# One eps step for all columns of a shared norm, instead of one for the rms columns and one for the layer-norm columns

## The chip, the cores and the metric

The kernel runs on one core of a Trainium2 chip. The metric is the device time of one execution in microseconds (us). In the text DVE is VectorE, ACT is ScalarE, PE is TensorE, POOL is GpSimd and SP is SyncE, which issues DMAs here.

## The reference

One layer, on x of 16 sequences x 512 tokens x 128 features, all in float32:

```
LN(v)  = (v - mean(v)) / sqrt(var(v) + 1e-5)             # layer norm
rms(v) = v * rsqrt(mean(v*v) + 1e-6) * weight
l2(v)  = v * rsqrt(sum(v*v) + 1e-6)                      # per head, 16 heads of 8

n    = rms(x)
q, k = l2(silu(n @ Wq)), l2(silu(n @ Wk)); v = silu(n @ Wv); beta = sigmoid(n @ Wb)
o    = delta_rule(q, k, v, beta)                         # a scan over 512 tokens, state 8x8 per head
h    = x + o @ Wo;  y = rms(h)
z    = LN(x + h + (silu(y @ Wg) * (y @ Wu)) @ Wd)        # F = 512
out  = LN(z + fp8_round(z / iscale) * iscale @ (W8 * wscale).T + bias)
```

Five quantities per token need the factor 1/sqrt(something + eps): head sums of q and k (eps 1e-6), x and h (1e-6), and the two layer norms (1e-5).

## The kernel before

**Staging.** The 512 tokens of a sequence are cut into 16 segments of 32 tokens. `every_iteration` runs s from -4 to 15 on each engine; iteration s does the scan of segment s, and beside it the other stages of the segments around it: projections of s+2, solve of s+1, read-out of s-1, gate and up products of s-2, the fp8 product of s-4, and so on. Text and code number the iterations by s. Every engine has its instructions in an order written out by hand, and semaphores tie them.

**The scan on DVE.** A segment is 8 chunks of 4 tokens. A chunk is 7 slots: `ws_prod` (product with the state), a reduce (`scan_bank`), `outer_bank` (outer product), and four updates of `states`. So an iteration has 56 slots, numbered from 0: slots 0, 7, 14 are `ws_prod`, 1, 8, 15 reduces, 2, 9, 16 outer products. `w_rows_in` copies rows at a few slots, `pair_sums` stands at slot 29, and the products `gated` with the SiLU gate at slots 36 and 39 (`GATED_SLOTS`). The first of them waits for ACT's gate tile (L724).

**The norm on DVE.** All factors of an iteration are computed together, in one tile of 144 columns: 128 for the head sums (q, k), 4 for x, 4 for h, 4 for z, 4 for r (the last layer norm). `sumsq` holds the sums, `radicand` the value under the root, and the factor `rs` comes from an integer seed and three Newton rounds of three instructions (`x`, `xyy`, `y`, L1199 to L1202). The steps are put one by one behind the slots in `NORM_SLOTS`. In iterations 3 to 15 there are 13 steps: `rms` (adds 1e-6 to the columns below COL_Z), `ln` (8 columns, (sum + D*1e-5) / D^3), `seed`, nine Newton steps, and `mean` (`nmean_rs` = -mean * rs). Iterations -3 to 2 have no `ln` and no `mean`: 11 steps. The first step waits for all sums (`ready`), among them the raw rows that SP's DMAs bring (`raw_in`); the seed waits for the readers of the old factors (`free`).

**Who waits for the norm.** `norm_end[s]` is the count after the last step. ACT waits for it before it scales y (`scale_y`), and, later in its order, w, yout, xn, and the sums of h, r and z; POOL waits for it in `prepare` (L1031). `norm_begun` (the first step) lets ACT and SP overwrite `sumsq`.

**Behind it.** ACT scales y; PE transposes it (`ps_g`, L397), ACT copies `yT`, PE does four pairs of gate and up products (L436, L437), ACT the SiLUs, two of them for POOL and two (L724) for DVE. POOL does `prepare`, the two gate products, `clip`, `solve`, and then the read-out product of the first half of the states (`qs_prod`, L299); the second half follows when the scan of the segment is done. PE sums these products (`ps_p`, L420) between the products for the next segments.

**Scales.** ACT squares x and h with `scale=RMS`, 1/sqrt(D), so that their sums are means; the head sums come from PE and are copied by ACT to `ssT`. DVE multiplies ln1 into Wq, Wk, Wv, Wb and ln2 into Wg, Wu once, at the start.

Of the kernel before, what the change touches and what calls it, by code (L numbers as in the profile page):

```python
# [22 lines left out]
P = 128  # L23
# [3 lines left out]
ALU = mybir.AluOpType  # L27
ACT = mybir.ActivationFunctionType
AX_X = mybir.AxisListType.X

RMS_EPS = 1e-6
LN_EPS = 1e-5
# [7 lines left out]
RSQRT_STEPS = ("x", "xyy", "y") * 3  # L40

NORM_SLOTS = (1, 2, 3, 4, 5, 7, 9, 10, 12, 13, 14, 15, 16)
EXPONENT_SLOT = 45
QUANT_OPS = 4
MOMENTS = ("z13", "r11", "r12", "z14", "z15", "r13", "r14", "r15")
# [6 lines left out]
def build(nc, x, Wq, Wk, Wv, Wb, Wo, ln1, ln2, Wg, Wu, Wd, W8, bias, iscale, wscale, out):  # L54
    NB, S, D = x.shape
# [14 lines left out]
    J = TOK // P  # L70
    R = P // T
    HALF = T // 2
    SCAN_OPS = 3 + C
    SEG_OPS = NCH * SCAN_OPS

# [7 lines left out]
    COL_X, COL_H, COL_Z, COL_R, COLS = (QK + i * J for i in range(5))  # L83
# [5 lines left out]
    with ctx:  # L89
# [17 lines left out]
        ln1c, ln2c = sb("ln1c", [P, 1]), sb("ln2c", [P, 1])  # L107
# [7 lines left out]
        sumsq, rs = sb("sumsq", [P, COLS]), sb("rs", [P, COLS])  # L115
        last_stats, last_moments_of = sb("last_stats", [P, 8, J, 6]), sb("last_moments", [P, 8, J, 2])
        last_rs, last_shift = sb("last_rs", [P, 8, J]), sb("last_shift", [P, 8, J])
        mean, nmean_rs = sb("mean", [P, 2 * J]), sb("nmean_rs", [P, 2 * J])
# [10 lines left out]
        ssT = sb("ssT", [P, TOK])  # L129
# [44 lines left out]
        ps_x = psum("ps_x")  # L174
# [16 lines left out]
        radicand = scan_bank[:, rad_at:newton_at]  # L191
# [13 lines left out]
        qkv_w_scaled, w_scaled = sem("qkv_w_scaled"), sem("w_scaled")  # L205
        const_ok, init_ok = sem("const_ok"), sem("init_ok")
        norm_ok = sem("norm_ok")
# [4 lines left out]
        sqT_ok, ssp_ok, ssT_ok = sem("sqT_ok"), sem("ssp_ok"), sem("ssT_ok")  # L212
# [48 lines left out]
        def norm_steps(name):  # L261

            lo, hi = norms[name]
            return ["rms"] * (lo < COL_Z) + ["ln"] * (hi > COL_Z) + ["seed"] \
                + [*RSQRT_STEPS] + ["mean"] * (hi > COL_Z)

        norm_end = {FIRST: 0}
        for name in norms:
# [423 lines left out]
        @block.scalar  # L692
        def _(sc):
            activation = nc.scalar.activation
            RMS = float(D) ** -0.5

            def tiles(func, dst, src, accum=None, bias_of=None, scale_of=None, scale=1.0):

# [188 lines left out]
            def body(s, par, pair_of, has):  # L887
                if has(2):
                    silu_projection(s + 2, 0)
                if has(2):  # L890
                    silu_projection(s + 2, 1)
                if has(2):
                    silu_projection(s + 2, 2)
                if has(2):
                    sc.wait_ge(qkv_ok, (s + 2) * 5 + 2)
                    wait(sc, ssp_ok, s + 2)
                    activation(sqT[:].rearrange("p n t -> p (n t)"), qkvT[:, 0:2, :].rearrange("p n t -> p (n t)"),
                               ACT.Square).then_inc(sqT_ok, 1)
                if has(2):
                    sc.wait_ge(proj_ok, (s + 2) * 4 + 4)  # L900
                    activation(betaT[:], projection_banks[3][0:H, :], ACT.Tanh, scale=0.5).then_inc(qkv_ok, 1)  # L901
                if has(-1):
                    copy_sums(s - 1, 0)
                if has(1):
                    n = s + 1
                    sc.wait_ge(raw_in, (n + 1) * LANE_DMAS)
                    wait(sc, scan_ok, done(s) * SEG_OPS)
                    wait(sc, u_ok, done(s))
                    for sl in range(SL):
                        last = activation(wu_rows[1 - par][:, :, sl, DK:2 * DK],  # L910
                                          raw[:, 2, sl, :, :].rearrange("p d t -> p t d"), ACT.Copy, scale=-1.0)
                    last.then_inc(v_ok, 1)
                if has(2):
                    sc.wait_ge(qkv_ok, (s + 2) * 5 + 4)
                    activation(betaT[:], betaT[:], ACT.Copy, scale=0.5, bias=0.5).then_inc(qkv_ok, 1)
                if has(2):
                    sc.wait_ge(ssp_ok, s + 3)
                    activation(ssT[P // 2:P, :], ps_x[P // 2:P, :], ACT.Copy).then_inc(ssT_ok, 1)
                if has(4):
                    wait(sc, norm_ok, norm_begun(s))  # L920
                    sc.wait_ge(x_in[par], (pair_of + 3) * (16 * R))
                    tiles(ACT.Square, xx, xa[par], accum=sumsq[:, COL_X:COL_X + J], scale=RMS).then_inc(ssx_ok, 1)
                if has(-2):
                    scale_y(s - 2, norm_end[s])
                if has(-4):
                    copy_xqT(s - 4)
                if has(-2):
                    copy_yT(s - 2)
                if has(-1):
                    copy_sums(s - 1, 1)  # L930
                if has(-3):
                    scale_w(s - 3, norm_end[s])
                if has(-2):
                    silu_gate(s - 2, 0)
                    silu_gate(s - 2, 1)
                if has(-3):
                    scale_xs(s - 3)
                if has(-5):
                    scale_yout(s - 5, norm_end[s])
                if has(-2):  # L940
                    silu_gate(s - 2, 2)
                if has(3):
                    sc.wait_ge(norm_ok, norm_end[s])
                    wait(sc, xtr_ok, s + 3)
                    tiles(ACT.Copy, xn, xa[1 - par], scale_of=rs_x).then_inc(xn_ok, 1)
                if has(-2):
                    silu_gate(s - 2, 3)
                if has(-1):
                    copy_h(s - 1, norm_end[s])
                if has(3):  # L950
                    sc.wait_ge(xtr_ok, s + 4)
                    wait(sc, proj_ok, (s + 3) * 4)
                    activation(xT[:], ps_x[:], ACT.Copy).then_inc(xT_ok, 1)
                if has(-4) and s < LAST:
                    mean_r(s - 4, norm_end[s])
                    variance_r(s - 4)
                if has(1):
                    n = s + 1
                    sc.wait_ge(solve_ok, (n + 1) * SOLVE_OPS)
                    activation(ws_prod[1 - par][:, :, :, :, DK], wu_rows[1 - par][:, :, :, DK:2 * DK],  # L960
                               ACT.Copy).then_inc(u_ok, 1)
                if has(-2) and s < LAST:
                    mean_z(s - 2, norm_end[s])
                    variance_z(s - 2)
# [197 lines left out]
        def _(dve):  # L1162
            V = nc.vector
# [5 lines left out]
            def scale_qkv_weights():  # L1169
                dve.wait_ge(qkv_w_in, QKV_WEIGHTS)  # L1170
                for w in (wq, wk, wv, wb):
                    V.tensor_scalar(w[:], w[:], ln1c[:, 0:1], None, ALU.mult).then_inc(qkv_w_scaled, 1)

            def scale_weights():
                dve.wait_ge(w_in, WEIGHTS)
                for w in (wg, wu):
                    V.tensor_scalar(w[:], w[:], ln2c[:, 0:1], None, ALU.mult).then_inc(w_scaled, 1)
                V.reciprocal(isc_inv[:], isc[:]).then_inc(w_scaled, 1)
                dve.wait_ge(w_scaled, 3)
                V.tensor_scalar(isc_round[:], isc_inv[:], ROUND, None, ALU.mult).then_inc(w_scaled, 1)  # L1180

                dve.wait_ge(w8_tr, 1)
                V.tensor_scalar(w8t[:], ps_z[:, 0:P], wsc[:, 0:1], isc[:, 0:1], ALU.mult,
                                ALU.mult).then_inc(w_scaled, 1)
                dve.wait_ge(w_scaled, 5)
                V.tensor_copy(w8part[0][:], w8t[:]).then_inc(w_scaled, 1)
                dve.wait_ge(w_scaled, 6)
                V.tensor_tensor(w8t[:], w8t[:], w8part[0][:], ALU.subtract).then_inc(w_scaled, 1)
                dve.wait_ge(w_scaled, 7)
                V.tensor_copy(w8part[1][:], w8t[:]).then_inc(w_scaled, 1)  # L1190
                dve.wait_ge(w_scaled, 8)
                V.tensor_tensor(w8part[2][:], w8t[:], w8part[1][:], ALU.subtract).then_inc(w_scaled, 1)
# [11 lines left out]
            def norm(name, i, ready, free):  # L1204

                lo, hi = norms[name]
# [3 lines left out]
                step, base = steps[i], norm_end[name] - len(steps)  # L1210
                if i == 0:
                    for signal, value in ready:
                        wait(dve, signal, value)
                if step == "rms":
                    c1 = min(hi, COL_Z)
                    V.tensor_scalar(radicand[:, lo:c1], sumsq[:, lo:c1], RMS_EPS, None, ALU.add).then_inc(norm_ok, 1)
                    return
                if step == "ln":
                    c0 = max(lo, COL_Z)
                    V.tensor_scalar(radicand[:, c0:hi], sumsq[:, c0:hi], D * LN_EPS, float(D) ** -3, ALU.add,  # L1220
                                    ALU.mult).then_inc(norm_ok, 1)
                    return
                dve.wait_ge(norm_ok, base + i)
# [8 lines left out]
                else:  # L1232
                    c0 = max(lo, COL_Z)
# [251 lines left out]
```

## Time and profile before

| | us |
|---|---|
| median of 3 runs | 634.0 (632.57 to 634.13) |
| profiled execution, device time | 638.79 |
| its span, first to last instruction | 637.1 |
| DVE busy in it | 538.9 (85%) |
| PE busy | 489.5 (77%) |
| POOL busy | 472.8 (74%) |
| ACT busy | 414.7 (65%) |

Busy times are of one profiled execution. The mean granted TensorE clock in it was 0.916 of full speed. An instruction's row has its start, its duration and, in brackets, how long its engine had been idle and who released it; durations of neighbours on DVE overlap, so what an instruction costs is seen from start to start.

### The profile page before, as it was taken

The page shows a single profiled execution, that of the slowest core. Times are in us where ns is not written, and L with a number is a line of the kernel's source. Part 1 is how long each engine was busy: PE and PEld are TensorE (multiplying, and loading weights), DVE is VectorE, ACT ScalarE, POOL GpSimd, SP SyncE. Part 2 cuts the span into 40 slices and gives each one's busy share as a digit, 9 for nine tenths or more (in the row PEclk, how much of TensorE's full clock was granted, in tenths as well). Part 3 has the DMA queues.
Part 4 walks back from the last instruction along what each step waited for, and adds up shares of the span by engine and source line. Part 5 has one row for each costly group of instructions (what it writes and reads, how often), then busy time and mean ns, then how long its engine had stood idle before and what let it go on. Part 6 is the DMA issues. An engine that isn't in the chain of part 4 may idle for free.

```text
span 637.1 us, 8918 instructions
## 1 busy us (share of the span) xinstructions
PE 489.5 (77%) x2121; PEld 304.3 (48%) x2121; DVE 538.9 (85%) x1451; ACT 414.7 (65%) x1283; POOL 472.8 (74%) x343
## 2 busy tenths in 40 slices
PE   2742454788779888888888888888889878789872
PEld 1210143555355555464555555555555454557541
DVE  3025999998899899989899999999999899987676
ACT  4544143456649788796969797979696748373573
POOL 1043768685798989798989898989898898946430
PEclk9777667799789999898999999999999889799996
DMA  4464505353533536261716262626253532021112
GB/s 124 61 124 100 116 1 91 87 90 89 89 90 66 113 59 136 52 142 28 149 37 114 67 122 74 122 74 113 65 98 81 94 86 61 7 52 32 17 34 50
DMA packets 205716, 51.07 MB, mean 80 GB/s; under 512 B 163168, under 2 KB 205408, under 8 KB 205664
## 3 DMA queue, kind: packets, MB, share of 16 engines
q1 hardware_dynamic: 205376, 50.37, 37.5%
q8 instruction: 17, 0.28, 0.2%
q14 instruction: 35, 0.29, 0.2%
q10 hardware_dynamic: 288, 0.13, 0.1%
HBM read 27.93 MB, written 22.54 MB: 79 GB/s over the span
## 4 chain that ended last, share of the span: by engine, by line
PE 39%; POOL 25%; DVE 17%; issue 10%; ACT 5%; SPq 1%; DMA 1%; POOLq 0%; ACTq 0%; DVEq 0%
PE ps_p L420 16%; POOL qs_prod L299 9%; POOL wu_rows L1066 7%; POOL solve_tmp L1063 7%; DVE states L1341 4%; PE ps_z L539 4%; PE ps_g L436 3%; DVE ws_prod L1325 3%; DVE outer_bank L1332 3%; PE ps_g L437 3%; PE ps_x L436 2%; DVE scan_bank L1330 2%; PE ps_p L437 2%; PE ps_h L539 2%; PE ps_g L397 2%
## 5 line engine op out<-in xcount | busy, mean ns | idle before, releaser
L420 PE MATMUL ps_p<-qs_prod,ident 128*128 128x256 f32 x496 | 125.0, 410 | 40.5 <-POOL qs_prod L299 39.2
L1341 DVE TENSOR_TENSOR states<-states,outer_bank 128x128 f32<-128x128 f32 x512 | 145.5, 284 | 11.1
L299 POOL TENSOR_TENSOR qs_prod<-states,qn_rows 128x2048 f32<-128x2048 f32 (+1 forms) x32 | 145.2, 4543 | 1.9 <-DVE states L1341 1.4
L420 PEld LDWEIGHTS ps_p<-qs_prod,ident 128*128 128x128 f32 x496 | 100.7, 206 | 74.6 <-POOL qs_prod L299 51.3
L1330 DVE TENSOR_REDUCE scan_bank<-ws_prod 128x64 f32<-128x576 f32 x128 | 97.1, 759 | 3.2
L1325 DVE TENSOR_TENSOR ws_prod<-scan_bank,states 128x512 f32<-128x512 f32 x128 | 88.4, 690 | 4.9
L1332 DVE TENSOR_TENSOR outer_bank<-scan_bank,kb_rows 128x512 f32<-128x512 f32 x128 | 89.0, 695 | 2.4
L1031 POOL TENSOR_TENSOR wu_rows<-raw,rs 128x512 f32<-128x512 f32 x16 | 23.2, 1451 | 83.0 <-DVE rs L1202 57.7
L1066 POOL TENSOR_TENSOR wu_rows<-wu_rows,solve_tmp 128x768 f32<-128x768 f32 (+2 forms) x48 | 61.0, 1271 | 3.8
L1088 POOL TENSOR_TENSOR act<-pool_gate,pool_up 128x512 f32<-128x512 f32 x30 | 38.3, 1276 | 27.5 <-ACT pool_up L721 21.4
L1063 POOL TENSOR_TENSOR solve_tmp<-pair,wu_rows 128x768 f32<-128x768 f32 (+2 forms) x48 | 51.5, 1072 | 7.2 <-DVE pair L1350 4.7
L570 PE MATMUL ps_z<-wd,act 128*128 128x128 f32 x448 | 53.2, 277 | 1.5 <-DVE act L1301 1.5
L570 PEld LDWEIGHTS ps_z<-wd,act 128*128 128x128 f32 x448 | 51.2, 192 | 2.1 <-DVE act L1301 2.0
L397 PE MATMUL ps_x<-ident,xn 128*128 128x128 f32 x64 | 11.9, 317 | 43.7 <-ACT xn L703 28.5
L703 ACT ACTIVATE y<-h,rs 128x128 f32<-128x128 f32 x64 | 20.4, 390 | 36.6 <-DVE nmean_rs L1234 26.6
L436 PE MATMUL ps_g<-yT,wg 128*128 128x512 f32 x60 | 34.8, 664 | 9.6 <-ACT yT L753 9.6
L901 ACT ACTIVATE betaT<-ps_x 16x512 f32<-16x512 f32 x16 | 9.4, 586 | 49.6 <-PE ps_x L535 49.6
L960 ACT ACTIVATE ws_prod<-wu_rows 128x512 f32<-128x512 f32 x16 | 18.3, 1144 | 34.8 <-POOL wu_rows L1066 34.8
L1050 POOL TENSOR_TENSOR pair_prod<-wu_rows,kb_rows 128x384 f32<-128x384 f32 (+2 forms) x48 | 33.4, 723 | 1.3
L437 PE MATMUL ps_g<-yT,wu 128*128 128x512 f32 x60 | 34.2, 654 | 0.0
L436 PE MATMUL ps_x<-yT,wg 128*128 128x512 f32 x60 | 32.5, 625 | 0.0
L397 PEld LDWEIGHTS ps_x<-ident,xn 128*128 128x128 f32 x64 | 8.0, 160 | 48.9 <-ACT xn L703 36.3
(190 smaller groups left out, 1156.6 us busy)
## 6 DMA issues: line engine op xcount, KB each, us to landing
d_qkv<-qkvT SPq DMA_DIRECT2D x48, 256.0 KB, 4.7
raw<-d_qkv SPq DMA_DIRECT2D x32, 384.0 KB, 3.9
xa<-in_L_attn_hidden_states SPq DMA_DIRECT2D x64, 64.0 KB, 2.8
xr<-in_L_attn_hidden_states SPq DMA_DIRECT2D x64, 64.0 KB, 2.2
d_o<-o_lane SPq DMA_DIRECT2D x16, 256.0 KB, 2.1
oT<-d_o SPq DMA_DIRECT2D x16, 256.0 KB, 3.4
out<-yout SPq DMA_DIRECT2D x60, 64.0 KB, 2.7
d_stat<-ssT SPq DMA_DIRECT2D x32, 32.0 KB, 1.9
```

The costliest lines, as they stand in the source:

```text
L299: return tensor_tensor(qs_prod[half][:, :, cols].rearrange("p k (t s v) -> p t s v k", s=SL, v=DK), states[:, t0:t0 + count].rearrange("p ...
L420: last = mm(ps_o, ident[:], qs_prod[half][:, k, :], start=(k == 0), stop=(k == DK - 1))
L436: mm(to_gate[:], wg[:, c * P:(c + 1) * P], yT[:], start=True, stop=True)
L437: mm(to_up[:], wu[:, c * P:(c + 1) * P], yT[:], start=True, stop=True).then_inc(gu_ok, 1)
L570: last = mm(ps_z[:, j * P:(j + 1) * P], act[:, c, j * P:(j + 1) * P], wd[:, c, :], start=False, stop=(j == J - 1 and c == FC - 1))
L1063: tt(tmp, coef.unsqueeze(4).broadcast_to(shape), wc[:, :, j:j + 1].broadcast_to(shape), ALU.mult).then_inc(solve_ok, 1)
L1066: tt(wc[:, :, j + 1:C], wc[:, :, j + 1:C], tmp, ALU.subtract).then_inc(solve_ok, 1)
L1088: tt(act[:, c, :], pool_gate[c][:], pool_up[c][:], ALU.mult).then_inc(pool_act_ok, 1)
L1325: V.tensor_tensor(ws_prod[par][:, t0:t0 + C, :, :, 0:DK], w_chunks[:, c % 2 * C:c % 2 * C + C].unsqueeze(3).broadcast_to([P, C, SL, DK, DK ...
L1330: V.tensor_reduce(nu, ws_prod[par][:, t0:t0 + C], AX_X, ALU.add).then_inc(scan_ok, 1)
L1332: V.tensor_tensor(outer.rearrange("p c (s v k) -> p c s v k", s=SL, v=DK), nu.unsqueeze(4).broadcast_to([P, C, SL, DK, DK]), kb_rows[par][ ...
L1341: V.tensor_tensor(states[:, t0 + i, :], states[:, (t0 + i - 1) % T, :], outer[:, i, :], ALU.subtract).then_inc(scan_ok, 1)
```

## The change

All 144 columns get the same first step, (sum + D * 1e-5) * D^-3, which is the one of the layer norms. To make it right for the others, their sums arrive in that scale: x and h are squared with `scale` sqrt(10), so that the result is rs = D / sqrt(10) times the wanted factor, and that factor goes into the weights that are scaled at the start; the head sums are multiplied by D^3 and shifted by a bias when ACT copies them. The steps `rms` and `ln` become one step `eps`, the last slot of `NORM_SLOTS` goes, and in iterations 3 to 15 the steps behind the first move one place forward in the list: the seed from slot 3 to 2, the first Newton step from 4 to 3, and so on, `mean` from 16 to 15.

```
-NORM_SLOTS = (1, 2, 3, 4, 5, 7, 9, 10, 12, 13, 14, 15, 16)
+NORM_SLOTS = (1, 2, 3, 4, 5, 7, 9, 10, 12, 13, 14, 15)
...
+    RMS_FACTOR = (LN_EPS / RMS_EPS) ** 0.5 / D
...
-            return ["rms"] * (lo < COL_Z) + ["ln"] * (hi > COL_Z) + ["seed"] \
-                + [*RSQRT_STEPS] + ["mean"] * (hi > COL_Z)
+            return ["eps", "seed", *RSQRT_STEPS] + ["mean"] * (hi > COL_Z)
...
-            RMS = float(D) ** -0.5
+            RMS = (LN_EPS / RMS_EPS) ** 0.5
...
-                    activation(ssT[P // 2:P, :], ps_x[P // 2:P, :], ACT.Copy).then_inc(ssT_ok, 1)
+                    activation(ssT[P // 2:P, :], ps_x[P // 2:P, :], ACT.Copy, scale=float(D) ** 3,
+                           bias=float(D) ** 3 * RMS_EPS - D * LN_EPS).then_inc(ssT_ok, 1)
...
-                    V.tensor_scalar(w[:], w[:], ln1c[:, 0:1], None, ALU.mult).then_inc(qkv_w_scaled, 1)
+                    V.tensor_scalar(w[:], w[:], ln1c[:, 0:1], RMS_FACTOR, ALU.mult, ALU.mult).then_inc(qkv_w_scaled, 1)
...
-                    V.tensor_scalar(w[:], w[:], ln2c[:, 0:1], None, ALU.mult).then_inc(w_scaled, 1)
+                    V.tensor_scalar(w[:], w[:], ln2c[:, 0:1], RMS_FACTOR, ALU.mult, ALU.mult).then_inc(w_scaled, 1)
...
-                if step == "rms":
-                    c1 = min(hi, COL_Z)
-                    V.tensor_scalar(radicand[:, lo:c1], sumsq[:, lo:c1], RMS_EPS, None, ALU.add).then_inc(norm_ok, 1)
-                    return
-                if step == "ln":
-                    c0 = max(lo, COL_Z)
-                    V.tensor_scalar(radicand[:, c0:hi], sumsq[:, c0:hi], D * LN_EPS, float(D) ** -3, ALU.add,
+                if step == "eps":
+                    V.tensor_scalar(radicand[:, lo:hi], sumsq[:, lo:hi], D * LN_EPS, float(D) ** -3, ALU.add,
                                     ALU.mult).then_inc(norm_ok, 1)
                     return
```

## Rows read from the trace of the kernel before

**Rows 1.** The page: span, and each engine's busy us (share of span) xinstructions.

```profile
span 637.1 us, 8918 instructions
...
PE 489.5 (77%) x2121; PEld 304.3 (48%) x2121; DVE 538.9 (85%) x1451; ACT 414.7 (65%) x1283; POOL 472.8 (74%) x343
```

**Rows 2.** List of waits: who waited for whom, total us, times, longest.

```profile
ACT y L703 <- DVE nmean_rs L1234: 26.6, 12, 3.8
...
DVE act L1301 <- ACT gate L724: 14.0, 15, 2.3
...
DVE scan_bank L1216 <- DMA raw<-d_qkv: 12.6, 3, 9.5
```

**Rows 3.** Timeline of DVE, iteration 8: start us, us, instruction, [idle before <-releaser].

```profile
319.78 0.76 DVE L1330 TENSOR_REDUCE scan_bank<-ws_prod 128x64 f32<-128x576 f32 x1
...
320.65 0.69 DVE L1332 TENSOR_TENSOR outer_bank<-scan_bank,kb_rows 128x512 f32<-128x512 f32 x1
321.25 0.16 DVE L1220 TENSOR_SCALAR scan_bank<-sumsq 128x8 f32<-128x8 f32 x1
321.37 0.29 DVE L1341 TENSOR_TENSOR states<-states,outer_bank 128x128 f32<-128x128 f32 x1
...
328.00 0.75 DVE L1330 TENSOR_REDUCE scan_bank<-ws_prod 128x64 f32<-128x576 f32 x1
328.66 0.29 DVE L1202 SCALAR_TENSOR_TENSOR rs<-scan_bank,rs 128x144 f32<-128x144 f32 x1
...
329.48 0.15 DVE L1234 SCALAR_TENSOR_TENSOR nmean_rs<-mean,rs 128x8 f32<-128x8 f32 x1
329.60 1.25 DVE L1341 TENSOR_TENSOR states<-states,outer_bank 128x128 f32<-128x128 f32 x4
```

**Rows 4.** Timeline of DVE, iteration 2, which has no `ln` step.

```profile
116.98 0.76 DVE L1330 TENSOR_REDUCE scan_bank<-ws_prod 128x64 f32<-128x576 f32 x1
...
125.13 0.75 DVE L1330 TENSOR_REDUCE scan_bank<-ws_prod 128x64 f32<-128x576 f32 x1
125.91 0.70 DVE L1332 TENSOR_TENSOR outer_bank<-scan_bank,kb_rows 128x512 f32<-128x512 f32 x1
126.65 1.25 DVE L1341 TENSOR_TENSOR states<-states,outer_bank 128x128 f32<-128x128 f32 x4
```

**Rows 5.** Timelines of ScalarE, POOL, PE and DVE, behind iteration 8's norm.

```profile
329.67 1.28 ACT L703 ACTIVATE y<-h,rs 128x128 f32<-128x128 f32 x4 [1.62 <-DVE nmean_rs L1234]
...
339.83 0.58 ACT L724 ACTIVATE gate<-ps_g 128x512 f32<-128x512 f32 x1
...
329.76 1.45 POOL L1031 TENSOR_TENSOR wu_rows<-raw,rs 128x512 f32<-128x512 f32 x1 [1.74 <-issue]
...
331.04 0.63 PE L397 MATMUL ps_g<-ident,y 128*128 128x128 f32 x4 [0.99 <-issue]
332.36 1.12 PE L436 MATMUL ps_g<-yT,wg 128*128 128x512 f32 x2 [0.69 <-ACT yT L753]
...
339.49 0.76 DVE L1330 TENSOR_REDUCE scan_bank<-ws_prod 128x64 f32<-128x576 f32 x1
340.44 0.69 DVE L1301 TENSOR_TENSOR act<-gate,ps_g 128x512 f32<-128x512 f32 x1 [0.19 <-ACT gate L724]
```

**Rows 6.** Timeline of POOL: the starts of `prepare` in iterations 7 and 9.

```profile
295.48 1.46 POOL L1031 TENSOR_TENSOR wu_rows<-raw,rs 128x512 f32<-128x512 f32 x1 [1.72 <-issue]
...
362.35 1.45 POOL L1031 TENSOR_TENSOR wu_rows<-raw,rs 128x512 f32<-128x512 f32 x1 [1.72 <-issue]
```

**Rows 7.** Iteration 7: DVE and PE; then a window: us, PE busy, clock, DMA.

```profile
307.85 0.69 DVE L1301 TENSOR_TENSOR act<-gate,ps_g 128x512 f32<-128x512 f32 x1 [1.90 <-ACT gate L724]
...
298.07 1.97 PE L436 MATMUL ps_g<-yT,wg 128*128 128x512 f32 x2 [0.69 <-ACT yT L753]
...
298.08:303.38 5.30, 5.30 (x9) 0.68 0.51 107
```

**Rows 8.** Timeline of PE, iteration 14, before the transposes of y.

```profile
528.34 0.63 PE L397 MATMUL ps_g<-ident,y 128*128 128x128 f32 x4 [0.53 <-issue]
```

## The prediction

> **What bounds the kernel now.** I read the page first. No engine is full: VectorE (DVE) is busy 538.9 us, TensorE (PE) 489.5 and GpSimd (POOL) 472.8 of 637.1 [rows 1]. So the answer is in the waits. The list of waits shows where the norm chain matters: in 12 of the 13 iterations that this change shortens, ScalarE's scale of y stands idle for the last norm instruction, `nmean_rs` (26.6 us in all), and DVE itself stands idle 15 times, 14.0 us in all, for the SiLU gate of ScalarE [rows 2]. This is a loop. DVE runs the norm in the gaps of the scan; its end releases ScalarE (y) and POOL (`prepare`); y goes through transposes, gate and up products and SiLU to the gate tile, for which DVE waits at slot 36; then DVE goes on to the next norm.
>
> The timelines of iteration 8 give the length of each leg. The norm ends at 329.48 + 0.15 = 329.63; ScalarE starts at 329.67, POOL at 329.76, after idling 1.62 and 1.74 us; PE idled 0.99 us before the transposes of y and 0.69 before the gate products; the gate tile is done at 339.83 + 0.58 = 340.41, and DVE starts at 340.44 [rows 3, 5]. From 329.63 to 340.41 nothing waits for anything else. POOL's starts give the period: 329.76 to 362.35 is 32.59 us. The iteration before that one took 34.28 [rows 5, 6], and its wait at slot 36 was 1.90 instead of 0.19 [rows 7]. The rows on PE say why: the same two idle stretches, but then the granted clock was 0.68 of full over the gate products (it fell from the 2.4 to the 1.2 GHz level), and they took 1.97 us for a pair that otherwise takes 1.12 [rows 5, 7]. Three iterations (6, 7, 13) are of this kind; seven (5, 8 to 12, 14) wait 0.18 or 0.19; iterations 3, 4 and 15 wait 1.63, 0.65 and 2.27, and the rest of the 14.0 us lies behind the loop.
>
> **Part 1: DVE's own time.** One instruction of 8 columns goes (0.16 us long), in 13 iterations. What it costs is read from starts: the outer product to the first state update takes 321.37 - 320.65 = 0.72 us with it between them [rows 3], and 126.65 - 125.91 = 0.74 where nothing is between them [rows 4]. The state update must wait for the outer product anyway; the removed instruction sits in that shadow. The section on fixed latency in the Trainium skill's page "VectorE: DVE Perf Modes" gives every Vector instruction a fixed term, 58 cycles plus one per column at 0.96 GHz. By it the sum for this part would be an estimate of 13 x 0.07 = 0.9 us more; the trace disagrees for this slot, as above, and the row decides.
>
> But the other eleven steps move. The seed takes slot 2, the last y step slot 14, and `nmean_rs` slot 15. Iteration 2 has no `ln` step and so already runs the first eleven at exactly these slots, at 136 columns instead of 144. From the reduce of slot 1 to the first state update after slot 16 it takes 126.65 - 116.98 = 9.67 us [rows 4]; iteration 8 takes 329.60 - 319.78 = 9.82 [rows 3]. Ten instructions of 8 more columns, at the 0.13 us by which 144 columns (0.29 us) take longer than 8 (0.16) [rows 3], give back 0.08; `nmean_rs` between the reduce and the outer product falls into a space of 0.78 [rows 4] and is hidden as the removed one was. So DVE gains 9.82 - 9.75 = 0.07, say 0.08 us per iteration; bounds 0 and 0.16.
>
> **Part 2: the norm's end.** Now it ends 329.63 - 319.78 = 9.85 us after that reduce. After: the reduce of slot 15 starts 125.13 - 116.98 = 8.15 us on [rows 4], plus 0.08 for width; `nmean_rs` follows a reduce after about 0.66 (328.00 to 328.66 in iteration 8) and lasts 0.15: 9.04. So everything that waits for the norm is released **0.81 us** earlier against the scan.
>
> **Part 3: what DVE gets back.** In the common iteration DVE could start slot 36 at 339.49 + 0.66 = 340.15 and starts at 340.44 [rows 5]: 0.29 us. With 0.08 of its own, 0.37 us per iteration; then the gate is ready 0.44 us before DVE comes, and DVE is the bound at 32.59 - 0.37 = 32.2 us. In an iteration with a fallen clock the wait is 1.99 and the whole 0.81 is got back. Iteration 3 (wait of 1.63) gives 0.81. Iteration 4 gives nothing: it is the one in which y does not wait for the norm, since PE is late, and DVE then waits for the raw rows from memory (one of the three waits of [rows 2]), which come through the same late PE. At the end the 0.44 still held ahead pays out as well, because iteration 15 waits 2.27. Sum with common iterations only: 0.81 + 9 x 0.37 + 0.81 = 4.95 us. With the three falls left in place each gives 0.44 more: 6.3.
>
> **Part 4: the clock.** PE's idle stretch before the transposes lies between the end of its read-out sums, which hang on the norm of the iteration before (through POOL's solve and product), and y, which hangs on this one. With a period shorter by 0.37 it shrinks from 0.99 to 0.62 us. Falls came in three of the nine steady iterations with about 1 us here, and not in iteration 14, where it was 0.53 [rows 8]. So I expect most of the three to go. A fall costs 34.28 - 32.59 = 1.69 us. All three gone: 4.95 + 3 x 1.69 = 10.0 us. The Trainium skill ("TensorE: Matmul & The Clock Gate", Part 1) has the chip halve the clock after an idle spell; the rows agree in direction, and which idle spell is enough I take from them alone.
>
> **Part 5: costed at nothing.** The copy of the head sums on ScalarE gains a scale and a bias, as `betaT` has one line before; it stands ahead of ScalarE's 1.62 us of idle time, and costs up to that if the cover goes. The weights' scale gains a second factor in six one-time instructions. The waits for the sums stand ahead of the first step in both kernels. The waits for the readers of the old factors move from slot 3 to slot 2, ahead of the outer product's first update and not behind it; all of these readers have their last work in the iteration before, so nothing is added. No DMA is added; SP's queue waits for the first step alone. DVE's waits for raw rows: three in all, none in the steady part [rows 2].
>
> **The sum.** Against the profiled execution, 638.8 us (span 637.1 and 1.7 around it), it is 10.0: 628.8. The median of the runs, 634.0, is 4.8 us below that execution, as much as 2.8 falls. If its runs had none, they give 634.0 - 4.95 = 629.0; if they had three, 624.0. Between them, nearer the former, I take **627.0 us**.
>
> **Rivals.**
> - *The clock still falls.* For it: the 0.69 us stretch and the short transposes between stay, and iterations with equal idle time fell or did not. Then the gain is 5 to 6.3 less any added fall: about 629 for the median. 0.15.
> - *DVE gives only part.* Something close behind takes the place of the gate, for instance POOL's product over the second half of the states, which can't start before the scan's end, or ScalarE's statistics ahead of the next norm. For it: POOL is busy in all but 1.74 us of the iteration. Against: that 1.74 only shrinks to about 0.9. Half the gain of part 3: 630 to 632. 0.09.
> - *The change does not shorten the loop* and leaves only DVE's 0.08: 634.0 - 1.0 = 633.0, no change that can be told. For it: 0.29 us of the gate wait is little, and starts are read to 0.01 us on one execution. 0.09.
> - *Slower: more falls.* One mechanism, at the gate products: a fall costs 1.69 less the 0.44 that the gate is ahead, 1.25 us. Against a gain of 4.95, four more falls than before are about even, and from the fifth on the kernel is slower; in all ten steady iterations it is +12.5 - 4.95, about 641.5. For it: the period changes, and the same idle stretch fell in one iteration and not in the next. Against: the stretch becomes shorter. 0.05.
>
> The forecast itself holds 0.62, with 624 to 629.5 as its own range. A measurement of this kernel can tell about 0.3% (1.9 us) from no change. Faster by more: 0.62 + 0.15 + 0.09 = 0.86; within: 0.09; slower: 0.05. Range: 622.5 (three falls gone and DVE's gain at its bound of 0.16) to 631.5, which leaves out the third and fourth rival and a little of the second.
>
> **What would show it.** Step `nmean_rs` starts about 0.8 us after a reduce's start and ahead of the outer product; y starts 9.1 instead of 9.9 us after the slot-1 reduce; the wait of 0.19 at slot 36 is gone in the common iterations; POOL's period is 32.2 us; POOL's idle time before `prepare` is about 0.9 to 1.4; PE idles about 0.6 us before the transposes, and no or one iteration has the clock fallen there. Wrong if the period stays 32.6 (then another wait holds DVE), if the slot-1 to slot-16 stretch of DVE is not shorter, or if over four iterations show gate products at the 1.2 GHz level.

## The result, and the profile after

The median fell from 633.83 us (631.46 to 635.91, 6 runs) to 617.88 us (616.74 to 618.62, 6 runs). The ratio is 0.9732, with a 95% interval of 0.9705 to 0.9758: 17.0 us by the ratio, 15.3 to 18.7. The forecast was 627.0, its range ended at 622.5. The direction was right and the gain was more than twice as large.

The page of the kernel after, as in [rows 1]:

```profile
span 614.9 us, 8905 instructions
...
PE 477.2 (78%) x2121; PEld 299.4 (49%) x2121; DVE 531.2 (86%) x1438; ACT 414.6 (67%) x1283; POOL 472.9 (77%) x343
```

The span is 22.2 us shorter, and DVE is busy 7.7 us less. The list of waits of the kernel after, as in [rows 2]; the last line is from the list of DVE alone:

```profile
ACT y L703 <- DVE nmean_rs L1230: 18.1, 13, 3.2
...
DVE scan_bank L1216 <- DMA raw<-d_qkv: 9.2, 2, 8.4
...
DVE act L1297 <- ACT gate L724: 3.6, 3, 1.9
```

The scale of y still waits for the norm, in one iteration more. DVE's wait for the gate tile went from 14.0 us in 15 times to 3.6 in three, all three behind the steady part (iterations 5 to 14). Iteration 8 on DVE's timeline, to be read beside [rows 3]:

```profile
306.06 0.76 DVE L1326 TENSOR_REDUCE scan_bank<-ws_prod 128x64 f32<-128x576 f32 x1
306.73 0.30 DVE L1216 TENSOR_SCALAR scan_bank<-sumsq 128x144 f32<-128x144 f32 x1
306.94 0.69 DVE L1328 TENSOR_TENSOR outer_bank<-scan_bank,kb_rows 128x512 f32<-128x512 f32 x1
...
314.30 0.75 DVE L1326 TENSOR_REDUCE scan_bank<-ws_prod 128x64 f32<-128x576 f32 x1
314.96 0.16 DVE L1230 SCALAR_TENSOR_TENSOR nmean_rs<-mean,rs 128x8 f32<-128x8 f32 x1
315.08 0.70 DVE L1328 TENSOR_TENSOR outer_bank<-scan_bank,kb_rows 128x512 f32<-128x512 f32 x1
315.82 1.26 DVE L1337 TENSOR_TENSOR states<-states,outer_bank 128x128 f32<-128x128 f32 x4
...
325.71 0.76 DVE L1326 TENSOR_REDUCE scan_bank<-ws_prod 128x64 f32<-128x576 f32 x1
326.38 0.68 DVE L1297 TENSOR_TENSOR act<-gate,ps_g 128x512 f32<-128x512 f32 x1
...
331.99 0.42 DVE L1238 TENSOR_SCALAR magic<-xs_round 128x512 int32<-128x512 int32 x1
```

From the slot-1 reduce (306.06) to the norm's end (314.96 + 0.16 = 315.12) it takes 9.06 us; 9.04 was worked out. To the first state update behind it, 315.82 - 306.06 = 9.76; 9.75 was worked out. The `act` step at 326.38 follows its reduce by 0.67 us with no wait. The other engines behind that norm, ScalarE, POOL and PE, as in [rows 5, 6]:

```profile
315.15 1.28 ACT L703 ACTIVATE y<-h,rs 128x128 f32<-128x128 f32 x4 [0.82 <-DVE nmean_rs L1230]
...
315.25 1.45 POOL L1032 TENSOR_TENSOR wu_rows<-raw,rs 128x512 f32<-128x512 f32 x1 [0.92 <-issue]
...
331.41 0.72 POOL L1067 TENSOR_TENSOR wu_rows<-wu_rows,solve_tmp 128x256 f32<-128x256 f32 x1
332.09 9.35 POOL L299 TENSOR_TENSOR qs_prod<-states,qn_rows 128x2048 f32<-128x2048 f32 x2
...
347.02 1.45 POOL L1032 TENSOR_TENSOR wu_rows<-raw,rs 128x512 f32<-128x512 f32 x1 [0.93 <-issue]
...
316.52 0.63 PE L397 MATMUL ps_g<-ident,y 128*128 128x128 f32 x4 [0.18 <-issue]
```

POOL's `prepare` goes from 315.25 to 347.02: a period of **31.77 us** where 32.2 was forecast and 32.59 was measured before. PE idles 0.18 us before the transposes of y, not 0.62. The window over the gate products of this iteration (us, busy of PE, PEld, DVE, ACT, POOL, granted clock, DMA share, GB/s) has the full clock, where [rows 7] had 0.68:

```profile
317.82:323.12 5.30, 5.28 (x13) 2.40 (x14) 5.08 (x11) 4.49 (x10) 5.16 (x7) 1.00 0.46 100
```

**Where the 22.2 us of span lie.** PE's transposes of y mark each iteration in both traces. First the kernel before, iterations 2 to 5 (iteration 14 is in [rows 8]), with the gate products of iteration 3, and the window over these:

```profile
128.79 0.60 PE L397 MATMUL ps_g<-ident,y 128*128 128x128 f32 x4
...
161.37 0.81 PE L397 MATMUL ps_g<-ident,y 128*128 128x128 f32 x4 [2.19 <-issue]
...
162.87 2.07 PE L436 MATMUL ps_g<-yT,wg 128*128 128x512 f32 x2 [0.69 <-ACT yT L753]
...
197.32 0.60 PE L397 MATMUL ps_g<-ident,y 128*128 128x128 f32 x4
...
229.77 0.63 PE L397 MATMUL ps_g<-ident,y 128*128 128x128 f32 x4 [1.00 <-issue]
```

```profile
162.87:168.17 5.30, 5.30 (x7) 2.20 (x8) 5.06 (x12) 2.93 (x7) 3.74 (x5) 0.50 0.49 105
```

Then the kernel after, iterations 2, 3, 4, 5 and 14:

```profile
126.51 0.60 PE L397 MATMUL ps_g<-ident,y 128*128 128x128 f32 x4
...
157.66 0.63 PE L397 MATMUL ps_g<-ident,y 128*128 128x128 f32 x4 [0.74 <-issue]
...
189.38 0.63 PE L397 MATMUL ps_g<-ident,y 128*128 128x128 f32 x4 [0.15 <-issue]
...
221.16 0.63 PE L397 MATMUL ps_g<-ident,y 128*128 128x128 f32 x4 [0.18 <-issue]
...
507.35 0.60 PE L397 MATMUL ps_g<-ident,y 128*128 128x128 f32 x4
```

| stretch | before | after | saved |
|---|---|---|---|
| start to iteration 2 | 128.79 | 126.51 | 2.28 |
| 2 to 3 | 32.58 | 31.15 | 1.43 |
| 3 to 4 | 35.95 | 31.72 | 4.23 |
| 4 to 5 | 32.45 | 31.78 | 0.67 |
| 5 to 14 | 298.57 | 286.19 | 12.38 |
| 14 to the end | 108.76 | 107.55 | 1.21 |

The 12.38 are nine periods shorter by 0.82, 7.4 us, and three falls of the clock of 1.69 each. Two things here were not in the prediction: 0.82 where 0.37 was expected, and 4.23 in iteration 3. The start to iteration 2 is scatter at least in part: a second profile of the kernel before has iteration 2 at 126.77.

### The profile page after: what moved, and what is told of

It is laid out like the page before. It is cut to its first block, busy times and chain, and to the rows that moved or that the text cites. A ratio compares the mean times of both kernels' runs of the same rounds, so it can differ in the third digit from the quotient of the medians.

```text
span 614.9 us, 8905 instructions
## 1 busy us (share of the span) xinstructions
PE 477.2 (78%) x2121; PEld 299.4 (49%) x2121; DVE 531.2 (86%) x1438; ACT 414.6 (67%) x1283; POOL 472.9 (77%) x343
## 4 chain that ended last, share of the span: by engine, by line
DVE 57%; PE 15%; issue 10%; POOL 7%; SPq 4%; ACT 3%; DMA 3%; DVEq 0%; ACTq 0%; POOLq 0%
DVE states L1337 15%; DVE ws_prod L1321 10%; DVE outer_bank L1328 10%; DVE scan_bank L1326 7%; PE ps_p L420 6%; POOL qs_prod L299 3%; DVE act L1297 2%; DVE scan_bank L1202 2%; DVE scan_bank L1200 2%; POOL wu_rows L1067 2%; DVE scan_bank L1309 2%; POOL solve_tmp L1064 2%; PE ps_z L539 1%; DMA raw<-d_qkv 1%; SPq L347 1%
## 5 line engine op out<-in xcount | busy, mean ns | idle before, releaser
L420 PE MATMUL ps_p<-qs_prod,ident 128*128 128x256 f32 x496 | 121.9, 402 | 37.9 <-POOL qs_prod L299 36.7
L420 PEld LDWEIGHTS ps_p<-qs_prod,ident 128*128 128x128 f32 x496 | 98.5, 201 | 71.0 <-POOL qs_prod L299 48.6
L436 PE MATMUL ps_g<-yT,wg 128*128 128x512 f32 x60 | 32.2, 618 | 9.6 <-ACT yT L753 9.6
L437 PE MATMUL ps_g<-yT,wu 128*128 128x512 f32 x60 | 30.6, 592 | 0.0
L436 PE MATMUL ps_x<-yT,wg 128*128 128x512 f32 x60 | 30.6, 592 | 0.0
```

The source lines that it names most:

```text
L420: last = mm(ps_o, ident[:], qs_prod[half][:, k, :], start=(k == 0), stop=(k == DK - 1))
L436: mm(to_gate[:], wg[:, c * P:(c + 1) * P], yT[:], start=True, stop=True)
```

## What shortens every iteration by another 0.45 us

The starts of DVE's `ws_prod` in iteration 8 cut the scan into eight chunks. Before they last 4.18, 3.69, 3.61, 4.27, 4.85, 4.22, 3.81 and 3.96 us, after 4.18, 3.62, 3.61, 4.27, 4.55, 3.75, 3.82 and 3.97. The second gained 0.07 (the norm steps), the fifth 0.30 (the gate wait), as forecast; the sixth gained 0.46. In it lies the step `exponents` of slot 45, `magic<-xs_round`, which the change does not touch. Timelines of DVE and POOL in the kernel before, there:

```profile
345.86 0.29 DVE L1341 TENSOR_TENSOR states<-states,outer_bank 128x128 f32<-128x128 f32 x1
346.06 0.89 DVE L1242 TENSOR_SCALAR magic<-xs_round 128x512 int32<-128x512 int32 x1
346.87 0.92 DVE L1341 TENSOR_TENSOR states<-states,outer_bank 128x128 f32<-128x128 f32 x3
...
345.95 0.72 POOL L1066 TENSOR_TENSOR wu_rows<-wu_rows,solve_tmp 128x256 f32<-128x256 f32 x1
346.63 4.73 POOL L299 TENSOR_TENSOR qs_prod<-states,qn_rows 128x2048 f32<-128x2048 f32 x1
```

DVE's instruction started 0.11 us behind POOL's last step of the triangular solve and lasted 0.89; the same instruction on the same operands in the rows of iteration 8 after started 0.58 behind it (331.41 to 331.99) and lasted 0.42. The groups of this line (times, us in all, mean ns), before and after:

```profile
L1242 DVE TENSOR_SCALAR magic<-xs_round 128x512 int32<-128x512 int32 x15 | 11.8, 784 | 0.1
```

```profile
L1238 DVE TENSOR_SCALAR magic<-xs_round 128x512 int32<-128x512 int32 x15 | 6.7, 444 | 0.0
```

11.8 - 6.7 = 5.1 us. The theory for the experiments: this DVE instruction and a POOL instruction can't use the memory of their operands (SBUF) at once, and whoever comes second waits for the first to end. The change moved DVE and POOL against each other: POOL's work hangs on the norm's end, the scan on DVE does not, so POOL now comes earlier against slot 45.

## The experiments

Each kernel was compared with the kernel before on the same chip; ratios are to that one. Its median was 634.75, 634.24 and 632.57 us in the three groups (23, 14 and 15 runs).

**The kernel before, again.** No edit to the work, to see the clock's scatter.

> The kernel before, unchanged, profiled once more. It asks how many iterations have the fallen clock over the gate products in another execution. If falls come and go from one execution to the next: ratio 1.000, and in the profile a number of 34.3 us periods between 0 and 6 that need not be the three of the first one (6, 7, 13). If they belong to the kernel: the same three. Port theory: the DVE step that makes `magic` (L1242) lasts 0.88 to 0.91 us again in the steady part.

Measured: 0.9975 (0.9945 to 1.0004). Its profile has falls in six steady iterations in a row (6 to 11, period 34.29), none in iteration 3 (granted clock 1.00 after 1.25 us of idle time). So the falls differ between executions of one kernel, and the three steady ones in the profile before were one draw.

**The merge without the move:** one eps step, the other steps at their old slots.

```diff
+OLD_SLOTS = (1, 3, 4, 5, 7, 9, 10, 12, 13, 14, 15, 16)
-                    if slot in NORM_SLOTS and s > FIRST:
+                    slots = OLD_SLOTS if s >= 3 else NORM_SLOTS
+                    if slot in slots and s > FIRST:
```

> The changed kernel with its twelve steps put at the old slots in iterations 3 to 15 (nothing at slot 2; seed at 3, mean at 16): the merge without the shift. All theories: the removed 8-column instruction is in the shadow of the outer product, so DVE gains 0 to 0.1 us per iteration; norm end as before. Prediction: about 633 (ratio 0.998 to 1.000), period 32.5 to 32.6, `magic` still 0.9 us. Rival, that each instruction costs its 0.12 us: 1.5 us less.

Measured: 1.0016 (0.9987 to 1.0044), period 32.60, `magic` 0.88 us. The removed instruction is worth nothing that can be told where it stood (at most 0.8 us by the interval), as Part 1 had it. This kernel also has the new scales on ScalarE and in the weights, so they cost nothing that can be told either, as Part 5 had it.

**The move without the merge:** both first steps, over 136 and 8 columns, stand in slot 1, and all others move forward.

```diff
-                        norm(s, NORM_SLOTS.index(slot),
+                        first = NORM_SLOTS.index(slot)
+                        both = "ln" in norm_steps(s)
+                        for i in (0, 1) if both and first == 0 else (first + both,):
+                            norm(s, i,
```

> The kernel before with its 13 steps kept, but `rms` and `ln` both behind slot 1, so that all others stand at the slots of the change. If the gain is the shift alone: nearly the time of the changed kernel, 617.9 plus 12 x 0.12 = 1.5 for the extra instruction between the reduce and the outer product, about 619.5 (ratio 0.977), norm end 0.7 us earlier, period 31.9, `magic` 0.42 to 0.45 us. If the merged instruction or the scales matter themselves: well above 622.

Measured: 624.39, 0.9831 (0.9789 to 0.9874), period 31.84; 619.5 was expected. Most of the gain comes from the move alone. It stays 6.3 us behind the change by the ratios, and its profile has one event of that size, in iteration 9. DVE, then POOL:

```profile
364.97 0.29 DVE L1341 TENSOR_TENSOR states<-states,outer_bank 128x128 f32<-128x128 f32 x1
365.40 4.72 DVE L1242 TENSOR_SCALAR magic<-xs_round 128x512 int32<-128x512 int32 x1
...
364.60 0.73 POOL L1066 TENSOR_TENSOR wu_rows<-wu_rows,solve_tmp 128x256 f32<-128x256 f32 x1
365.29 4.55 POOL L299 TENSOR_TENSOR qs_prod<-states,qn_rows 128x2048 f32<-128x2048 f32 x1
374.58 4.56 POOL L299 TENSOR_TENSOR qs_prod<-states,qn_rows 128x2048 f32<-128x2048 f32 x1 [4.74 <-DVE states L1341]
```

`magic` began 0.11 us after POOL's product, not before it, and lasted 4.72 us instead of 0.44. POOL's second product then waited 4.74 us for DVE. The two periods of that iteration and the next are 36.34 and 33.53, 6.2 us more than two of 31.84; a fall of the clock in iteration 10, behind 2.00 us of idle time of PE, is part of that. The state update before it starts at 364.97, so `magic` was due 0.20 later and came 0.43 later. This delay of 0.23 us is in iteration 9 of all five profiles of kernels that keep the two first steps and slot 45 (two of the kernel before and one each of three edited ones), and in iteration 9 of none of the other eight.

**The exponents step one slot earlier, in the kernel after:** `EXPONENT_SLOT = 44`. This puts it back beside POOL's last solve step and changes nothing else.

> The changed kernel with `exponents` (the DVE step that makes `magic`) one slot earlier, behind the outer product of chunk 6 instead of its first state update. Port theory (the step and a POOL instruction cannot use the second SBUF port at once; who comes later waits for the other's end): it now arrives some 0.3 us earlier, while POOL's last solve step still has 0.4 us to go, lasts 0.75 to 0.9 us again, and the period is 32.0 to 32.2: 3 to 5 us slower than the change, about 621.5. Rival (the 0.89 against 0.42 us has to do with data or ScalarE and not with POOL's place): `magic` stays 0.42, the time 617 to 618, as one filler more behind the outer product is cheaper by 0.1 than behind a state update.

Measured: 622.5, 0.9796 (0.9758 to 0.9833). DVE, then POOL:

```profile
334.53 0.77 DVE L1238 TENSOR_SCALAR magic<-xs_round 128x512 int32<-128x512 int32 x1
...
334.29 0.73 POOL L1067 TENSOR_TENSOR wu_rows<-wu_rows,solve_tmp 128x256 f32<-128x256 f32 x1
```

0.24 us behind POOL's start it lasts 0.77; the period is 32.10, 0.32 longer than after, and twelve times that is 3.8 us; the ratios say 4.1.

**The exponents step one slot later, in the kernel before:** `EXPONENT_SLOT = 46`.

> The kernel before with `exponents` one slot later, behind the second state update. Port theory: it starts 0.3 us later, POOL's last solve step has only 0.2 to 0.3 us to go, so it lasts 0.5 to 0.6 us; DVE's part of the loop is shorter by 0.3, the period of the iterations without a fall 32.3: about 3 us faster than before, 631.5. Where it comes after POOL's product has begun it would take 4.7 us. Rival (nothing to do with POOL's place): 0.89 us as before and 634.5.

Measured: 626.46, 0.988 (0.9838 to 0.9922), better than expected. DVE, then POOL:

```profile
341.32 0.58 DVE L1242 TENSOR_SCALAR magic<-xs_round 128x512 int32<-128x512 int32 x1
...
340.88 0.73 POOL L1066 TENSOR_TENSOR wu_rows<-wu_rows,solve_tmp 128x256 f32<-128x256 f32 x1
```

0.44 behind POOL's start it lasts 0.58. The period is 32.27 and PE's idle stretch 0.67 without any edit to the norm, and of its steady iterations only the one with 1.29 us of idle time fell; iteration 3 fell too. Twelve times 0.32 is 3.8 us of the 7.6. The rest is about what falls turn out to cost (the filled kernel below).

**The same edit in the kernel after:** `EXPONENT_SLOT = 46`, past the start of POOL's product.

> The changed kernel with `exponents` one slot later. Port theory: in the changed kernel it starts 0.58 us after the start of POOL's last solve step, which lasts 0.72; 0.3 us later POOL's product of 4.6 us has begun, and `magic` waits for all of it: 4.4 to 4.7 us long in every steady iteration, DVE's period 35.5 to 36.5, the kernel 40 to 55 us slower than the change, 660 to 670. Rival (not the port): 0.42 us and 618.

Measured: 659.14 (4 runs), 1.0405 (1.0345 to 1.0464), just short of the 660 to 670 expected. DVE, then POOL:

```profile
345.70 4.65 DVE L1238 TENSOR_SCALAR magic<-xs_round 128x512 int32<-128x512 int32 x1
...
344.83 0.73 POOL L1067 TENSOR_TENSOR wu_rows<-wu_rows,solve_tmp 128x256 f32<-128x256 f32 x1
345.51 4.55 POOL L299 TENSOR_TENSOR qs_prod<-states,qn_rows 128x2048 f32<-128x2048 f32 x1
354.48 4.55 POOL L299 TENSOR_TENSOR qs_prod<-states,qn_rows 128x2048 f32<-128x2048 f32 x1 [4.41 <-DVE states L1337]
```

0.19 us too late costs 4.65 us of DVE and then 4.41 of POOL, in this iteration and in the others from 6 to 14 except 11: the period is 35.97. In iterations 5 and 11 `magic` starts 0.43 or 0.44 us behind POOL's solve step, as at slot 46 in the kernel before, and lasts 0.58 and 0.57. The phases together show that `magic` waits for POOL's instruction to end; what the two engines share no row shows. `magic` ends 0.28 or 0.29 us behind the end of the POOL instruction that it met, in the kernel before (345.95 + 0.72 = 346.67, and 346.95), in the one event of iteration 9 (369.84 and 370.12), at slot 44 (335.02 and 335.30), and at slot 46 in both kernels (341.61 and 341.90; 350.06 and 350.35). Where it meets none, in the last iterations, it takes 0.42.

**The norm's mean back to slot 16, in the kernel after:** the last entry of `NORM_SLOTS` is 16 and not 15, so that y and `prepare` are released as late as before.

> The changed kernel with only its last norm step (mean, which everybody waits for) put back from slot 15 to 16. The eleven others stay early. If the earlier end of the norm is what pays: the norm's end goes back by 0.69 us, the gate is late again for slot 36, `magic` meets POOL's last solve step again (0.9 us), the period is 32.5 to 32.6, falls of the clock come back in some iterations: 631 to 634. If DVE's own order of steps pays: stays at 618 to 620.

Measured: 626.54, 0.9893 (0.9849 to 0.9938); 631 to 634 was expected. Period 32.51, `magic` 0.90, gate wait 0.20, as expected. By the ratios, 10.2 us of the change's 17.0 go with this one step. But 6.8 us of gain are left. PE's transposes in iterations 8 and 10, and the window over the gate products of iteration 10:

```profile
324.85 0.63 PE L397 MATMUL ps_g<-ident,y 128*128 128x128 f32 x4 [0.90 <-issue]
...
390.67 0.63 PE L397 MATMUL ps_g<-ident,y 128*128 128x128 f32 x4 [1.71 <-issue]
```

```profile
391.98:397.28 5.30, 5.30 (x9) 2.27 (x10) 5.06 (x12) 2.93 (x7) 3.66 (x6) 0.68 0.49 104
```

PE's idle stretch is 0.90 to 0.94 us, barely shorter than before, and none of the seven iterations that have it fell; the one with 1.71 did, and so did iteration 3. So in this profile there is no fall at about 0.92, and falls seemed worth more in the runs than the prediction had counted; the next experiment prices them.

**The falls alone:** in the kernel before, a pair of matmuls on constants stands ahead of the transposes of y in iterations 3 and 5 to 13; its output is never read.

```diff
+                    if s == 3 or 5 <= s <= 13:
+                        wait(pe, act_ok, (s - 2) * VC)
+                        mm(ps_g[1][:], ident[:], wg[:], start=True, stop=True)
```

> The kernel before with one pair of PE passes on constants (0.86 us) put into PE's idle stretch of 0.99 us before the transposes of y, in iterations 3 and 5 to 13; nothing else is changed. Clock theory: with the stretch cut to about 0.1 us the clock no longer falls over the gate products; periods 32.6 in all steady iterations, `magic` still 0.9 us. The time then says how much falls cost the kernel before in its runs: 626 to 627, as the two kernels whose stretch was 0.67 and 0.92 us, if they cost about 7 us; 632 to 633 if they cost 1 to 2 us as the prediction had it.

Measured: 627.78 (11 runs), 0.9938 (0.9911 to 0.9965): 3.9 us, 2.2 to 5.6. PE in iteration 8, then the window over its gate products:

```profile
322.67 1.02 PE L637 MATMUL ps_g<-wg,ident 128*128 128x512 f32 x2
323.76 0.66 PE L397 MATMUL ps_g<-ident,y 128*128 128x128 f32 x4
```

```profile
325.11:330.41 5.30, 5.30 (x13) 2.42 (x14) 5.06 (x12) 4.49 (x10) 5.17 (x7) 1.00 0.47 101
```

The pair fills 322.67 to 323.69, and the transposes start at 323.76. No iteration fell, the third included: from its transposes to the next ones it takes 32.96 us, 3.0 less than before. The steady iterations up to 12 are otherwise as before: periods of 32.55 to 32.59, `magic` 0.89 (0.66 in iteration 9, as before), gate wait 0.17 to 0.19. This is the price of the falls by itself, between the 7 us and the 1 to 2 us of the expectation's two cases. The medians of all runs of this group, 632.57 and 627.78, are 4.8 us apart. At 3.9 us the late mean's 6.8 are not fully explained: twelve periods shorter by 0.08 give 1.0, and 1.9 us stay open, within the error of its ratio (3.9 to 9.6 us).

**Can the collision be ruled out?** Three kernels let POOL's product over the first half of the states wait until `exponents` is done, so that DVE always goes first there: in the kernel after; the same without the last iteration; and the latter on the move without the merge.

```diff
+                if half == 0:
+                    wait(pool, exp_ok, n - 2)
```

> The changed kernel, in which POOL's product over the first half of the states also waits for `exponents` of that iteration, so that it cannot come first. In the changed kernel DVE was ahead by about 0.1 us each time, so nothing is to wait for: 617 to 618.5, ratio to before 0.973, the same period of 31.8; POOL at most 0.1 us later. If the single losses of 4.7 us (one was in the profile of the shift alone) also come in the changed kernel in other executions, this one has the narrower spread.

> The changed kernel with the guard of the run before (POOL's product over the first half waits for `exponents`) in all iterations but the last. In the guarded kernel all periods were 31.8 us, and the loss lay in iterations 14 and 15: there POOL's product, which otherwise starts early, waited for slot 45. Theory: 617.5 to 618.5, as the changed kernel. Rival, that the guard itself costs in the steady part: 622 to 629.

> The shift alone with the same guard. In its profile `magic` started 0.23 us late in one iteration, 9, behind POOL's product, and lasted 4.72 us; periods 36.34 and 33.53 instead of 31.84, 6.2 us. Port theory: with the guard the product comes after it, the 4.7 us are gone, 624.4 - 6.2 = 618.2 (617.5 to 619.5). Rival, that the 0.12 us instruction or something else makes the shift alone slower: stays at 624.

Measured: 628.83 (0.992, 0.9888 to 0.9952), 620.29 (0.9806, 0.9761 to 0.985) and 620.47 (0.9804, 0.9764 to 0.9843). In the first the period is 31.76 to 31.82 from iteration 3 to 12, and the loss is at the end: in iteration 15 of the change POOL's product starts 6.8 us ahead of `magic`, and here it waited 7.43 us, until DVE was past slot 45. The second takes most of that back; from iteration 4 to 5 it takes 33.47 us and from 14 to 15 33.36, where the change takes 31.79 and 31.89, and at iteration 15 DVE waits 2.37 us for the gate. Why the guard costs there was not tried. The third shows that the guard removes the 4.7 us event of iteration 9 (its period there is 32.05). With the merge and without it the time is then equal within the error. So what the merge is seen to be worth on top of the move is iteration 9: without a guard, the moved schedule needs it to stay clear of POOL's product. None of the three beats the change.

## Why the prediction was wrong

**Part 1 and Part 2 held.** 0.07 us per iteration of DVE's own, the norm's end 9.06 us behind the reduce, the first state update 9.76 behind it. The merge alone at 1.0016 confirms that the removed instruction lay in a shadow. What neither part had is that the moved schedule without the merge meets POOL's product once, 6 us.

**Part 3 failed in its bound.** "The gate is ready 0.44 us before DVE comes, and DVE is the bound at 32.2 us": DVE was the bound, but it was taken with its old busy time. Its 0.89 us instruction at slot 45 was half waiting for POOL, and POOL's place against the scan is what the change moves. The part was missed in the sum: 5.1 us by the groups of that line. It could be read before: in the trace of the kernel before the same instruction on the same shape lasts 419 to 908 ns, and the difference was a wait inside its duration that the list of waits does not have. The section "SBUF: two separate sides" in the Trainium skill's page "SBUF — State Buffer" says that DVE and GpSimd share one pair of ports, which the one that starts first holds for its whole instruction, against a DVE operation in a mode that needs both ports. By this the cost is what is left of POOL's instruction; the trace agrees, with 0.42, 0.58, 0.77, 0.89 and 4.65 us by phase. It was not weighed in the prediction.

**Part 3 also mis-sized iteration 3.** Its wait of 1.63 us at slot 36 was put down to the norm, worth 0.81. It was a fourth fall: the window shown above has a granted clock of 0.50, and the gate pair took 2.07 us. Of the 4.23 us saved there 3.0 are this fall, by the filled kernel.

**Part 4 held in direction and missed the size of the idle stretch.** It went from 0.99 to 0.18 us, since the period became shorter by 0.82 and not by 0.37: 0.99 - 0.82 = 0.17. No iteration fell in the profile. With the late mean seven iterations at 0.90 to 0.94 us did not fall either.

**The sum failed in its count of falls.** It took the median of the runs to hold between none and three, nearer none, because the profiled execution was 4.8 us above it. Its 627.0 leaves 634.0 - 4.95 - 627.0 = 2.05 us for falls. The filled kernel measures 3.9 us (2.2 to 5.6), iteration 3 with them, which is as much as 2.3 falls of 1.69. What a profile lies above the median is no count of its falls: the second profile of the kernel before had six and was 636.97 us, less than the first with four.

**The account.** Loop 4.95, as forecast, port 5.1, falls 3.9: 14.0 us, against 17.0 by the ratio (15.3 to 18.7). Of the 10.0 us by which the forecast of 7.0 was short, the port is 5.1, the falls are 1.9, and about 3 are not named. The check without the clock is the filled kernel against the kernel after. Between iteration 2 and iteration 14 their profiles differ by 10.8 us (391.68 and 380.84). The loop gives 4.95 there (0.81 for the norm's earlier end, 0.81 for iteration 3, nine times 0.37) and the port 4.7 (`magic` in iterations 3 to 13), 9.7 in all. Of the 1.1 left, 0.8 lies between iterations 2 and 3 (32.76 against 31.14, where the two profiles of the kernel before have 32.58 and 31.66) and 0.5 between 13 and 14 (33.21 against 31.93). The periods from 5 to 13 differ by 0.77 to 0.81, where 0.37 and 0.45 give 0.82. So the theory holds in the steady part, and what is not named lies at the two ends, which scatter by 1 to 2 us between profiles, or in the error of the ratios; no run separates these.

**The rivals.** None came true. "The clock still falls" and "slower: more falls" are out, since no steady iteration fell in the profile after and the time fell by 17 us; "DVE gives only part" had POOL as what comes close behind. It was POOL, with the other sign: it had been taking from DVE all along.

## What to carry to other kernels

Where an instruction has one shape and several durations in a trace, find what runs on the other engines at its start: here it was a wait that the lists don't show, and a change that shifts two engines against each other moves such a wait, up or down. Before calling an engine the bound, take its instructions at their shortest duration. And count events that come and go, such as a clock's falls, over several executions, or take them away in an experiment; the profile at hand is one draw.

## What the runs showed of the hardware

- One 0.42 us bit operation on DVE (128x512) takes 0.42 to 4.72 us by its phase against POOL. Between 0.58 us behind the start of POOL's last solve step, where it is free, and the start of the 4.55 us product is a gap of 0.1 us. The change's kernel lies on that edge: `magic` starts at 331.99, the product at 332.09. A delay of 0.23 would put it past, as in iteration 9 of the move without the merge.
- The other way round the price is small: where DVE goes first, POOL's product lasts 4.71 to 4.76 us, not 4.55.
- The 0.23 us by which `magic` comes late in iteration 9 of the five profiles named above costs nothing in three of them, 0.2 us of the period in the one with the guard and 4.7 us of DVE in one. It stays with an edit on PE alone (the filled kernel) and goes with one on DVE alone (the kernel before with `exponents` at slot 46); its cause was not tried.
- Idle stretches of PE of 0.90 to 0.94 us before the transposes had no fall in seven iterations. Those of 0.98 to 1.10 in iterations 5 to 13 had three in nine in one profile of the kernel before and six in eight in the other. Longer ones are not certain either. In iteration 3 the clock stayed after 1.25 and 1.49 us and fell after 1.74 to 2.19 (granted clock 0.73 and 0.50) in four profiles. In the kernel after with `exponents` at slot 46 it stayed at 1.00 after 1.95 to 1.97 us in iterations 7, 9 and 14, and fell after 1.95 in iteration 11 (0.68) and after 1.03 in iteration 3. Why one iteration falls and the next of equal rows doesn't is open.
